# A fused two-layer transformer kernel: the loop over the local-attention layers written out on all engines

## The chip, the cores and the metric

The kernel runs on one core of one Trainium2 chip. The metric is the device time of one execution in microseconds (us), the median of several. The engines named below are PE (TensorE, matrix products and transposes; PEld is its weight load), DVE (VectorE), ACT (ScalarE), POOL (GpSimd) and SP (SyncE, which here only issues DMAs).

## The reference, cut to what matters

Two transformer layers run over an input of 2 sequences of 1024 tokens with 128 features. In each layer an attention and a feed-forward branch read the same normed input, and both are added to the residual. The feed-forward branch of the first layer is itself a small network of six layers of local attention and a gated feed-forward part. The change touches this network alone:

```python
def attn_layer(x, Wqkv, qs, ksc, Wo):
    q, k, v = split(x @ Wqkv, 3)            # 16 heads of 64
    q = rotary(l2norm(q) * qs); k = rotary(l2norm(k) * ksc)
    out = local_attention(q, k, v)          # windows of 32, each also sees the one before
    return out @ Wo
def ffn_layer(x, g, bln, W1, b1, W2, b2):
    xn = layernorm(x) * g + bln
    a, gate = split(xn @ W1 + b1, 2)
    return a * gelu(gate) @ W2 + b2
for i in range(6):
    x = attn_layer(shift_tokens(x), ...) + x
    x = ffn_layer(shift_tokens(x), ...) + x
```

## The kernel before

The program has six stages, one after the other: load and first norm, causal attention (a loop over 8 pairs of heads), the six local layers (`windowed_layers`, from line 624), second norm, capped attention (a loop over pairs of heads) and the experts (a loop over pairs of experts). Each stage writes a separate instruction list for each engine, and the engines meet only at semaphores.

In `windowed_layers` the 2048 tokens are 16 tiles of 128 tokens. The work is laid out in slots. In slot n of a layer, PE projects v, k and q of tile n + 2 (lines 83 to 85: each product is the sum of three, of upper and lower halves), transposes the normed k and q of tile n + 1 (the "hats", line 793) and takes their scores (line 815, 64 small matmuls), transposes the probabilities of tile n (line 793), multiplies them with the values of the window (line 833, 64 small matmuls behind one dummy at line 828) and projects out (line 922). ACT moves results out of PSUM and takes exponentials, squares and gelu. DVE does the rotary products (lines 1117 and 1120), row maxima, sums and residuals. POOL adds the rotary halves (line 1267), takes the power of the norms (line 1279) and scales (line 1284). The feed-forward part for a group of four tiles is spread over the four slots after it. Matmuls on fp32 run as two passes: the 8 of line 922 stand in the trace as 16, the 64 of line 815 as 128.

The six layers follow each other without a pause: the last four slots of a layer are slots 16 to 19 of the layer's own count, in which the first tiles of the next layer are already projected. On each engine the code has three parts: an opening with slots 0 to 3 of layer 0, written out; a loop of five turns, each with slots 4 to 19 (16 slots); and a closing with slots 4 to 19 of the last layer, written out. Semaphores only count up. Inside the loop, the number that a wait compares with depends on the turn, so it is worked out in a register ahead of the wait (in the listings `REGISTER_ALU`, or `ISA` where several such steps are fused). In the opening and the closing the numbers are constants. In all three parts the same Python function `slot(region, layer, n)` issues the work; `layer` is a register value in the loop and a number outside it. The helper `turns.number` gives the semaphore count at which a turn of the two shared PSUM banks `psC` is over.

SP issues, for each tile, ten transfers that gather the window's values (`windows`), and near the start of each turn the 1536 KB of the next layer's projection weights (`load_raw`).

The loop's lines are 739 (SP), 934 (PE), 1088 (ACT), 1250 (DVE) and 1345 (POOL). Its end on each engine is a register step and a compare-and-branch back to the loop's head; on PE they stand under line 934. The loop of the causal attention ends in the same way under line 368. As built, the loop's body on PE has 3431 instructions here and 407 there.

Of the kernel before, what the change touches and what calls it, by code (L numbers as in the profile page):

```python
# [31 lines left out]
LAYERS = 6  # L32
# [586 lines left out]
def windowed_layers(nc, m, d):  # L619
# [9 lines left out]
    with ExitStack() as ctx:  # L629
# [50 lines left out]
        with nc.Block() as block:  # L680
            @block.vector
            def _(dve):

                nc.vector.memset(KT[:, :, :, :], 0.0).then_inc(o_ps, 1)
                nc.vector.memset(v[:, :, :, :], 0.0).then_inc(o_ps, 1)
# [15 lines left out]
        def tile(layer, n):  # L701

            return START + layer * NT + n
# [6 lines left out]
        @block.sync  # L710
        def _(sp):
            def load_raw(layer):
                sp.dma_start(w_raw[:, :], d["b_wqkv"][bass.ds(layer, 1)].rearrange("l d f -> (l d) f")).then_inc(raw_in, 16)

            def load_wo(layer):
                sp.dma_start(wo[:, :, :], d["b_wo"][bass.ds(layer, 1)].rearrange("l p h d -> (l p) h d")).then_inc(wo_in, 16)

            def load_ffn(layer):
                sp.dma_start(w1[:, :], d["b_w1"][bass.ds(layer, 1)].rearrange("l d f -> (l d) f")).then_inc(ffn_in, 16)
                sp.dma_start(w2[:, :, :], d["b_w2"][bass.ds(layer, 1)].rearrange("l p c d -> (l p) c d")).then_inc(ffn_in, 16)  # L720
                sp.dma_start(cols[:, :], d["b_cols"][bass.ds(layer, 1)].rearrange("l p c -> (l p) c")).then_inc(ffn_in, 16)

            def windows(layer, n):
                u = n % 2
                sp.wait_ge(v_ready, tile(layer, n) + 1)
                sp.wait_ge(o_ps, tile(layer, n) + 1)
                for e in range(2):
                    h = 64 * e
                    sp.dma_start(win[h:h + 32, u, 0, :], v[P - WIN:P, 1 - u, e, :]).then_inc(win_in[u], 16)
                    sp.dma_start(win[h + 32:h + 64, u, 0, :], v[0:WIN, u, e, :]).then_inc(win_in[u], 16)  # L730
                    for w in range(1, P // WIN):
                        sp.dma_start(win[h:h + 64, u, w, :], v[WIN * (w - 1):WIN * (w + 1), u, e, :]).then_inc(win_in[u], 16)

            load_raw(0)
            load_ffn(0)
            load_wo(0)
            for n in range(6):
                windows(0, n)
            with sp.Fori(0, LAYERS - 1) as layer:
                sp.wait_ge(w_split, START + 3 * layer + 3)  # L740
                load_raw(layer + 1)
                sp.wait_ge(table_done, START + 8 * layer + 8)
                sp.dma_start(m.rot_scale[:, :, :], d["rot_scale"][bass.ds(layer + 1, 1)].rearrange("l a f -> (l a f)")
                             .partition_broadcast(P).rearrange("p (a f) -> p a f", f=DH)).then_inc(scale_in, 16)
                for n in range(6, 22):
                    windows(layer, n)
                    if n == 17:
                        sp.wait_ge(tr_ps, turns.number("body", layer, 15, "w", "all"))
                        load_wo(layer + 1)
                sp.wait_ge(tr_dve, turns.number("body", layer, 19, "Y", "dve"))  # L750
                load_ffn(layer + 1)
            for n in range(6, NT):
                windows(LAYERS - 1, n)
            sp.wait_ge(ss_done, START + 2 * LAYERS * NT)
            sp.dma_start(m.x[:, :, :], d["x"].rearrange("(t p) d -> p t d", p=P)).then_inc(x_in, 16)
            sp.wait_ge(x_in, START + 16)
            sp.wait_ge(raw_in, START + LAYERS * 16)
            sp.wait_ge(wo_in, START + LAYERS * 16)
            sp.wait_ge(ffn_in, START + LAYERS * 48)
            sp.wait_ge(scale_in, START + (LAYERS - 1) * 16)  # L760
            sp.wait_ge(win_even, START + LAYERS * NT * 80)
            sp.wait_ge(win_odd, START + LAYERS * NT * 80)
# [3 lines left out]
        def _(pe):  # L766
# [164 lines left out]
            scores("first", 0, -1)  # L931
            for n in range(4):
                slot("first", 0, n, ffn=False)
            with pe.Fori(0, LAYERS - 1) as layer:
                for n in range(4, 20):
                    slot("body", layer, n)
            final = LAYERS - 1
# [5 lines left out]
        def _(act):  # L943
# [141 lines left out]
            exponential(0, 0)  # L1085
            for n in range(4):
                slot("first", 0, n, ffn=False)
            with act.Fori(0, LAYERS - 1) as layer:
                for n in range(4, 20):
                    slot("body", layer, n)  # L1090
            final = LAYERS - 1
# [5 lines left out]
        def _(dve):  # L1097
# [104 lines left out]
            def slot(region, layer, n, project_next=True, scores_next=True, ffn=True, attend=True):  # L1202
                f = n % 4 if ffn else None
                split = n == 13 and region == "body"
                if 0 < n <= NT or n > 0 and region == "body":
                    residual(region, layer, n - 1)
                if f == 2:
                    gated(region, layer, n - 1, 0)
                if f == 3:
                    gated(region, layer, n - 1, 2)  # L1210
                if attend:
                    row_sums(layer, n)
                if project_next:
                    rotate(layer, n + 2, "k", "cos")
                    rotate(layer, n + 2, "k", "sin")
                    norms(layer, n + 2, "k")
                    if split:
                        weights_lo(layer + 1, "v")
                        weights_lo(layer + 1, "k")
                if f == 0:  # L1220
                    ffn_statistics(region, layer, n)
                if f == 2:
                    gated(region, layer, n, 1)
                if attend:
                    weighted(region, layer, n)
                if project_next:
                    norms(layer, n + 2, "q")
                    rotate(layer, n + 2, "q", "cos")
                if f == 0:
                    ffn_offsets(layer, n)  # L1230
                if f == 3:
                    ffn_out(region, layer, n)
                if project_next:
                    rotate(layer, n + 2, "q", "sin")
                    if split:
                        weights_lo(layer + 1, "q")
                if scores_next:
                    subtract_maximum(region, layer, n + 1)
# [8 lines left out]
            subtract_maximum("first", 0, 0)  # L1247
            for n in range(4):
                slot("first", 0, n, ffn=False)
            with dve.Fori(0, LAYERS - 1) as layer:  # L1250
                for n in range(4, 20):
                    slot("body", layer, n)
            final = LAYERS - 1
# [5 lines left out]
        def _(pool):  # L1259
# [82 lines left out]
            normed(0, 0, "k", START + 3)  # L1342
            for n in range(-1, 4):
                slot("first", 0, n, ffn=False, shifted=False)
            with pool.Fori(0, LAYERS - 1) as layer:
                for n in range(4, 20):
                    slot("body", layer, n)
            final = LAYERS - 1
# [815 lines left out]
```

## Time and profile before

| | |
|---|---|
| median of 3 runs | 3581.77 us (3581.05 to 3584.75) |
| the profiled execution | 3574.24 us, of which its span is 3572.5 us |
| mean granted clock of TensorE | 0.966 |
| busy over the span | PE 87%, DVE 71%, POOL 68%, PEld 56%, ACT 57% |
| local layers, opening to closing | from about 750 to 2540 us of the span |

In the stretches of the local layers, the 40 slices of the page show PE at 8 or 9 tenths busy and POOL at 8 or 9. PE's granted clock is at 9 or more nearly everywhere there, with one slice at 7 ahead of the layers. The page's chain of work that ended last reaches back only into the experts, so what bounds the local layers has to be read from the waits and the timeline of that stretch. In these views, a matmul's idle time before it stands in brackets or in the waits' list with what ended it; "issue" means that the engine waited for nothing that the profile shows, that is, for its own next instruction.

### The profile page before, as it was taken

To read this page: it belongs to the slowest core of one execution; us is meant where nothing else is said; L and a number is where in the kernel's file an instruction comes from. 1 tells how busy PE (TensorE), PEld (TensorE's weight loads), DVE (VectorE), ACT (ScalarE), POOL (GpSimd) and SP (SyncE) were. 2 spreads that over 40 slices of the span, in tenths; PEclk is the share of its full clock that TensorE was granted. 3 is DMA by queue.
4 is the path that set the end of the run, shared out by engine and by line. 5 is a ranking of instruction groups with operands and counts; after the bars stand their busy time and mean duration, and the time that the engine had idled before them with its cause. 6 is when DMAs were issued, how large, how long until landed. Compare 5 with 4: busy or idle time off the path is not lost. (4 is left out here: it accounts for less than half of the span.)

```text
span 3572.5 us, 100226 instructions
## 1 busy us (share of the span) xinstructions
PE 3113.9 (87%) x39684; PEld 2005.0 (56%) x39684; DVE 2524.8 (71%) x3465; ACT 2023.5 (57%) x3078; POOL 2442.1 (68%) x1621
## 2 busy tenths in 40 slices
PE   5988998958998988898899898889559999999899
PEld 2444444447766766676676676667334444444387
DVE  3776667747786777677677677777447777777677
ACT  2555555536665666566565566666226666666533
POOL 3444444459998898899799899888227777777600
PEclk8999999979999999999999999999869999999999
DMA  1000000023222222322222222222000000000001
GB/s 41 6 5 7 5 5 5 5 64 83 61 67 76 64 58 67 87 61 66 77 61 65 78 66 57 67 68 61 25 3 4 3 3 3 3 3 3 7 18 29
DMA packets 87061, 137.48 MB, mean 38 GB/s; under 512 B 19761, under 2 KB 33969, under 8 KB 85809
## 3 DMA queue, kind: packets, MB, share of 16 engines
q1 hardware_dynamic: 86704, 132.31, 13.8%
q8 instruction: 275, 4.51, 0.5%
q14 instruction: 82, 0.66, 0.1%
HBM read 30.53 MB, written 1.05 MB: 9 GB/s over the span
## 5 line engine op out<-in xcount | busy, mean ns | idle before, releaser
L1267 POOL TENSOR_TENSOR b_t<-b_t 128x1024 f32<-128x1024 f32 x192 | 456.0, 2375 | 171.3 <-DVE b_t L1120 169.1
L1279 POOL TENSOR_TENSOR b_rn<-b_ss,minus_half 128x16 f32<-128x16 f32 x192 | 561.7, 2925 | 6.1
L486 POOL TENSOR_TENSOR a_prob<-a_prob,a_scale 128x1024 f32<-128x1024 f32 (+1 forms) x192 | 278.2, 1466 | 408.4 <-DVE a_scale L537 207.4
L1284 POOL TENSOR_TENSOR b_hat<-b_t,b_rn 128x1024 f32<-128x1024 f32 x192 | 365.3, 1902 | 8.4
L1715 ACT ACTIVATE c_prob<-c_psS 128x2048 f32<-128x2048 f32 x128 | 240.4, 1878 | 215.4 <-DVE c_pairs L1825 135.0
L437 ACT ACTIVATE a_prob<-a_psS,a_nmax 128x512 f32<-128x512 f32 (+3 forms) x384 | 219.3, 579 | 119.7 <-DVE a_nmax L511 119.7
L1755 POOL TENSOR_TENSOR c_acc<-c_acc,c_pairs 128x1024 f32<-128x1024 f32 x96 | 228.1, 2377 | 82.9 <-DVE c_pairs L1825 82.9
L793 PE MATMUL b_psC<-ident,b_hat 128*128 128x128 f32 x1536 | 239.4, 286 | 38.6 <-ACT b_hid L1022 16.5
L1596 PE MATMUL c_psS<-c_Q,c_K 64*128 64x512 f32 x1032 | 259.5, 621 | 3.8 <-ACT c_prob L1715 3.6
L1607 PE MATMUL c_psO<-c_prob,c_V 128*64 128x512 f32 x1024 | 246.3, 601 | 13.5 <-DVE c_heads L1814 13.5
L511 DVE TENSOR_REDUCE a_nmax<-a_psS 128x2 f32<-128x1024 f32 (+1 forms) x193 | 183.3, 950 | 99.6 <-PE a_psS L312 77.7
L1718 ACT ACTIVATE c_prob<-c_prob 128x2048 f32<-128x2048 f32 x128 | 244.6, 1911 | 4.1
L1127 DVE TENSOR_REDUCE b_ss<-x 128x16 f32<-128x1024 f32 x192 | 232.0, 1208 | 15.1 <-ACT x L956 15.1
L793 PEld LDWEIGHTS b_psC<-ident,b_hat 128*128 128x128 f32 x1536 | 172.7, 143 | 109.4 <-ACT b_KT L960 36.0
L83 PE MATMUL b_psA<-b_w_hi,b_xs_hi 128*128 128x512 f32 x384 | 183.7, 478 | 43.0 <-POOL b_xs_lo L1295 21.7
L922 PE MATMUL b_psC<-xnT,b_wo 128*128 128x128 f32 x1536 | 199.2, 282 | 14.6 <-issue 13.9
L1117 DVE TENSOR_TENSOR b_t<-b_psB,rot 128x1024 f32<-128x1024 f32 x96 | 117.6, 1225 | 130.9 <-ACT x L956 127.4
L324 PE MATMUL a_psT<-ident,a_prob 128*128 128x128 f32 x1182 | 174.9, 282 | 36.0 <-ACT a_probT L418 27.3
L922 PEld LDWEIGHTS b_psC<-xnT,b_wo 128*128 128x128 f32 x1536 | 183.5, 193 | 35.7 <-issue 28.3
L965 ACT ACTIVATE b_prob<-b_prob 128x1024 f32<-128x1024 f32 x96 | 101.5, 1058 | 176.5 <-DVE b_prob L1137 176.2
L1133 DVE TENSOR_REDUCE b_mx<-b_psD 128x16 f32<-128x1024 f32 x96 | 117.5, 1224 | 117.5 <-PE b_psD L815 117.4
L1825 DVE TENSOR_TENSOR c_pairs<-c_prob 128x1024 f32<-128x1024 f32 x96 | 193.1, 2012 | 0.0
(242 smaller groups left out, 7871.8 us busy)
## 6 DMA issues: line engine op xcount, KB each, us to landing
b_win<-b_v SPq DMA_DIRECT2D x576, 128.0 KB
b_win<-b_v SPq DMA_DIRECT2D x384, 64.0 KB
b_w_raw<-in_b_wqkv SPq DMA_DIRECT2D x6, 1536.0 KB, 7.1
b_wo<-in_b_wo SPq DMA_DIRECT2D x6, 512.0 KB, 3.5
e_w_gu<-in_e_gate_up SPq DMA_DIRECT2D x18, 128.0 KB, 2.1
b_w<-in_b_w SPq DMA_DIRECT2D x6, 341.0 KB, 3.2
a_wb<-in_a_wqkv SPq DMA_DIRECT2D x9, 192.0 KB, 2.4
a_wa<-in_a_wqkv SPq DMA_DIRECT2D x9, 192.0 KB, 2.4
```

The costliest lines, as they stand in the source:

```text
L486: nc.gpsimd.tensor_tensor(prob[:, i % 4, :, c * CH:c * CH + n], prob[:, i % 4, :, c * CH:c * CH + n], spread(scale[:, i % 2, c, :], 2, n), ...
L793: last = nc.tensor.transpose(dst[:, j * P:(j + 1) * P], src(j), m.ident[:, :])
L922: mm = nc.tensor.matmul(dst[:, 0:P], wo[:, hp, :], OT[:, hp, :], start=hp == 0, stop=hp == PAIRS - 1)
L1127: nc.vector.tensor_reduce(ss[:, x, :], sq[:, x, :].rearrange("p (h f) -> p h f", f=DH), AX.X, ALU.add)\
L1267: nc.gpsimd.tensor_tensor(t1[:, x, :], t1[:, x, :], t2[:, x, :], ALU.add).then_inc(pchain, 1)
L1279: nc.gpsimd.tensor_tensor(rn[:, x, :], ss[:, x, :], m.minus_half[:, 0:H], ALU.pow).then_inc(pchain, 1)
L1284: nc.gpsimd.tensor_tensor(hat[:, u, 1 - x, :].rearrange("p (hp e f) -> p e hp f", e=2, f=DH), t1[:, x, :].rearrange("p (e hp f) -> p e hp ...
L1596: last = nc.tensor.matmul(psS[:, k, e, :], K[h, keys], Q[h, b * S + qh * QW:b * S + (qh + 1) * QW], start=True, stop=True)
L1607: last = nc.tensor.matmul(psO[64 * e:64 * e + 64, :], V[:, b * TB + 2 * kp + k, 64 * e:64 * e + 64], prob[:, i % 2, k, e, :], start=kp == ...
L1715: nc.scalar.activation(prob[:, i % 2, :, :, :], psS[:, :, :, :], ACT.Tanh, scale=1.0 / SOFTCLAMP)\
L1718: nc.scalar.activation(prob[:, i % 2, :, :, :], prob[:, i % 2, :, :, :], ACT.Exp, scale=SOFTCLAMP * DH ** -0.5).then_inc(exp_done, 1)
L1755: nc.gpsimd.tensor_tensor(a, a, pairs[:, i % 2, :, :], ALU.add).then_inc(sum_done, 1)
```

## The change

On all five engines the Fori loop over the five turns becomes a Python `range`, so the five turns are written out, and `layer` is a number everywhere. All else stays.

```diff
-            with sp.Fori(0, LAYERS - 1) as layer:
+            for layer in range(LAYERS - 1):
                 sp.wait_ge(w_split, START + 3 * layer + 3)
                 load_raw(layer + 1)
...
-            with pe.Fori(0, LAYERS - 1) as layer:
+            for layer in range(LAYERS - 1):
                 for n in range(4, 20):
                     slot("body", layer, n)
...
-            with act.Fori(0, LAYERS - 1) as layer:
+            for layer in range(LAYERS - 1):
...
-            with dve.Fori(0, LAYERS - 1) as layer:
+            for layer in range(LAYERS - 1):
...
-            with pool.Fori(0, LAYERS - 1) as layer:
+            for layer in range(LAYERS - 1):
```

Operations, transfers and their order are the same on every engine; what goes are the register steps and the branches, and waits that compared with a register now compare with a constant. Counted in the built programs with fp32 matmuls as two passes of a weight load and a multiplication, one turn holds 10,947 instructions on PE before (5304 loads, 5304 multiplications, 339 others) and 10,802 after (194 others).

PE at the end of a turn, before: the scores, the last output projection, and then the branch.

```order
L815 MATMUL b_psD<-b_KT,b_QT 32x64 x64
L788 REGISTER_ALU
L918 REGISTER_ALU
L922 MATMUL b_psC<-xnT,b_wo 128x128 x8
L934 REGISTER_ALU
L934 COMPARE_AND_BRANCH
```

PE at the head of the turn, to which the branch goes back: two rows of fused register steps, and the projection of v in the next slot (`b_psA`).

```order
L934 ISA
L771 ISA
L83 MATMUL b_psA<-b_w_hi,b_xs_hi 128x512
L84 MATMUL b_psA<-b_w_hi,b_xs_lo 128x512
L85 MATMUL b_psA<-b_w_lo,b_xs_hi 128x512
```

PE at the same place after the change, between two turns.

```order
L815 MATMUL b_psD<-b_KT,b_QT 32x64 x64
L922 MATMUL b_psC<-xnT,b_wo 128x128 x8
L83 MATMUL b_psA<-b_w_hi,b_xs_hi 128x512
L84 MATMUL b_psA<-b_w_hi,b_xs_lo 128x512
L85 MATMUL b_psA<-b_w_lo,b_xs_hi 128x512
```

The matmuls stand as they stood; the register steps, the branch and the loop's head between them are gone.

POOL in the first slot of a turn, with the semaphores that each row waits for: the split of the shifted input (`b_xs_lo`), the add (`b_t`) and the scaling (`b_hat`), before.

```order
L1294 TENSOR_TENSOR b_xs_lo<-xaT,b_xs_hi 64x512 [waits b_xs_upper]
L1295 TENSOR_TENSOR b_xs_lo<-xaT,b_xs_hi 64x512
L1266 ISA [waits b_xs_ready]
L1267 TENSOR_TENSOR b_t<-b_t 128x1024 [waits b_rot_done]
L1317 ISA
L1283 REGISTER_ALU [waits b_tr_ps]
L1284 TENSOR_TENSOR b_hat<-b_t,b_rn 128x2x8x64 [waits b_pchain]
```

The same place after.

```order
L1294 TENSOR_TENSOR b_xs_lo<-xaT,b_xs_hi 64x512 [waits b_xs_upper,b_pchain]
L1295 TENSOR_TENSOR b_xs_lo<-xaT,b_xs_hi 64x512
L1267 TENSOR_TENSOR b_t<-b_t 128x1024 [waits b_rot_done,b_xs_ready]
L1284 TENSOR_TENSOR b_hat<-b_t,b_rn 128x2x8x64 [waits b_pchain,b_tr_ps]
```

The same waits are there; a second wait of an operation, which stood on a register step, now stands on an instruction that only waits (the listing adds it to the operation's row).

## Rows read from the trace of the kernel before

**Rows 1.** Engines' busy time, one turn: window, us, busy, clock, DMA share, GB/s
```profile
1141.00:1438.00 297.00, 263.62 (x5354) 203.73 (x5337) 222.66 (x257) 181.25 (x271) 262.68 (x181) 0.99 0.26 69
```

**Rows 2.** PE's waits in the loop, 845 to 2330: total us, times, longest us
```profile
PE b_psD L833 <- issue: 42.4, 30, 1.9
PE b_psD L815 <- issue: 28.2, 23, 1.7
PE b_psA L83 <- issue: 14.5, 4, 4.1
...
PE b_psC L922 <- issue: 12.3, 11, 1.8
```

**Rows 3.** Branch instructions of PE, lines 934 and 368: ns min/median/max, first, last
```profile
L934 PEldq COMPARE_BRANCH  x5: 83/4876/5582, 1141.5 to 2329.5; - x5
```
```profile
L368 PEldq COMPARE_BRANCH  x8: 76/208/240, 142.3 to 719.4; - x8
```

**Rows 4.** PE's timeline around the first branch: start us, us, operation, [idle before]
```profile
1141.37 2.05 PE L922 MATMUL b_psC<-xnT,b_wo 128*128 128x128 f32 x16
1147.18 0.72 PE L83 MATMUL b_psA<-b_w_hi,b_xs_hi 128*128 128x512 f32 x1 [3.76 <-issue]
...
1155.71 0.17 PE L828 MATMUL b_psD<-identb 128*128 128x1 bf16 x1
```

**Rows 5.** The same place where the loop has ended and no jump follows
```profile
2329.33 2.05 PE L922 MATMUL b_psC<-xnT,b_wo 128*128 128x128 f32 x16
...
2338.09 0.17 PE L828 MATMUL b_psD<-identb 128*128 128x1 bf16 x1
```

**Rows 6.** The same two rows at the second, third and fourth branch
```profile
1437.39 2.05 PE L922 MATMUL b_psC<-xnT,b_wo 128*128 128x128 f32 x16
...
1451.13 0.17 PE L828 MATMUL b_psD<-identb 128*128 128x1 bf16 x1
...
1733.96 2.05 PE L922 MATMUL b_psC<-xnT,b_wo 128*128 128x128 f32 x16
...
1748.66 0.17 PE L828 MATMUL b_psD<-identb 128*128 128x1 bf16 x1
...
2033.96 2.05 PE L922 MATMUL b_psC<-xnT,b_wo 128*128 128x128 f32 x16
...
2048.69 0.17 PE L828 MATMUL b_psD<-identb 128*128 128x1 bf16 x1
```

**Rows 7.** PE's busy time, granted clock and DMA share around the first branch
```profile
1141.37:1147.18 5.81, 2.05 (x23) 1.00 0.94 302
1147.18:1155.71 8.53, 7.80 (x34) 0.80 0.18 67
```

**Rows 8.** PE's timeline in the slot after, inside the small matmuls
```profile
1159.11 0.32 PE L833 MATMUL b_psD<-b_win,b_probT 64*32 64x64 f32 x8 [1.88 <-issue]
...
1166.07 0.48 PE L815 MATMUL b_psD<-b_KT,b_QT 64*32 64x64 f32 x33 [0.65 <-issue]
```

**Rows 9.** DMA queue that carries PE's instructions, 1141.5 to 1438: packets, MB, share
```profile
q8 instruction: 45, 0.74, 1.0%
```

**Rows 10.** PE's waits in the closing, 2330 to 2520
```profile
PE b_psD L815 <- issue: 5.3, 3, 1.9
...
PE b_psD L833 <- issue: 2.0, 2, 1.0
PE b_psC L922 <- issue: 1.6, 1, 1.6
```

**Rows 11.** Waits of POOL and of DVE in the loop, 845 to 2330
```profile
POOL b_t L1267 <- DVE b_t L1120: 143.4, 61, 7.4
```
```profile
DVE xbT L1163 <- issue: 12.7, 4, 5.1
```

**Rows 12.** POOL line 1284 in the loop, 845 to 2330, then closing, 2330 to 2500
```profile
L1284 POOL TENSOR_TENSOR b_hat<-b_t,b_rn 128x1024 f32<-128x1024 f32 x161 | 306.3, 1902 | 6.3
```
```profile
L1284 POOL TENSOR_TENSOR b_hat<-b_t,b_rn 128x1024 f32<-128x1024 f32 x19 | 36.2, 1903 | 1.4
```

## The prediction

> **What bounds the kernel now.** I first read the busy time of one turn of the loop: in 297 us PE is busy for 263.6 us and POOL for 262.7 us, the others far less [rows 1]. Two engines are near full, so the waits have to tell which one sets the pace. POOL's only large wait is for DVE, 143.4 us in five turns [rows 11]; DVE and ACT in turn wait for PE's results, and in the list of PE's own waits no wait for POOL appears. PE's list [rows 2] is led by "issue": in the loop PE stood 42.4 us ahead of line 833, 28.2 us ahead of line 815, 14.5 us ahead of line 83 and 12.3 us ahead of line 922 with nothing else to wait for, 97.4 us in all. PE is therefore the bound of this stretch, and what bounds PE beyond its own work is mostly the arrival of its instructions.
>
> This idle time is of two kinds. The first is the jump back. The four waits at line 83 (4.1 us at most) stand where the loop starts again, and the branch of line 934 takes 4.9 us (median) when it is taken, but 0.083 us when the loop ends [rows 3]. The branch of the causal attention's loop takes 0.21 us [rows 3]; that body has 407 built instructions and this one 3431. So it is the long body that makes the jump dear: its head is no longer at hand and has to be brought in again. The second kind lies inside straight code: PE halts in the middle of 64 equal small matmuls, 8 records ahead of their end in one place, 33 in the next [rows 8]. One turn brings 45 packets of PE instructions [rows 9] for 10,947 instructions, one packet for about 243. I read the halts as places where a packet ends inside the densest code: 64 small matmuls, each of two passes of load and multiplication, are 256 instructions, more than one packet, in a row.
>
> **The change part by part.** *The jump.* I measure from the start of the last output projection (line 922) to the dummy matmul at line 828 in the next slot, which is the same work with and without a jump. Without one it takes 2338.09 - 2329.33 = 8.76 us [rows 5]. With one it takes 1155.71 - 1141.37 = 14.34 us [rows 4], and at the other three 13.74, 14.70 and 14.73 us [rows 6]. The sum of the four is 57.51 us, and less 4 x 8.76 it is 22.5 us. It is more than the 14.5 us of idle time: the granted clock stood at 1.00 up to the jump and at 0.80 in the 8.53 us after it [rows 7], that is, part of that stretch ran at the lower of the two levels (1.2 instead of 2.4 GHz) after PE had stood for 3.76 us [rows 4]. The change removes the branch, and with it both. I take all of it, -22.5 us, since nothing shows that it is given back: from one line 828 to the next, the turns with a jump inside take 295.4, 297.5 and 300.0 us, and the one without takes 2338.09 - 2048.69 = 289.4 us [rows 4 to 6]. That is 8.2 us less than their mean, more than the 5.6 us of one jump. Against the 8.2 us, four jumps would be worth 33 us; the 2.6 us beyond the jump are other stretches at the lower clock and halts in straight code, which I keep for the range.
>
> The Trainium skill ("Runtime: NRT & Kernel Launch", section on instruction fetch mechanics) says the same of a jump, that a taken branch to a place outside the fetched window stalls until it is fetched; but it also says that crossings in straight code are mostly hidden because instructions are issued more slowly than they are brought. The trace differs on the second point, with 82.9 us of halts in straight code [rows 2]. By the page alone the written-out code would have no instruction waits left, and the sum would be 3581.8 - 22.5 - 82.9 = 3476 us. The closing is straight code already and halts for 8.9 us in 190 us [rows 10], so I give that time no chance.
>
> *Halts in straight code.* They stay, as the code must still be brought: 42.4 + 28.2 + 12.3 = 82.9 us in the 80 slots of the loop, 1.04 us a slot, in 64 halts of 1.3 us [rows 2]. But they move. In the loop each turn has the same packet ends; written out, a turn is 145 instructions shorter, and the ends fall elsewhere in each turn. The nearest rows are the closing, which is straight code with constants: 5.3 + 2.0 + 1.6 = 8.9 us in 190 us, or, with 1485 / 80 = 18.6 us a slot, 10.2 slots and 0.87 us a slot [rows 10]. With that rate 80 slots halt for 70 us, a gain of 13; with the loop's own rate the gain is 0. I take half, -7 us, as some ten slots are a small sample. Below nothing: if one more packet end in each turn met dense code, +6.5 us.
>
> *Waits with constants.* On PE 145 of 10,947 instructions a turn go. They are issued while earlier matmuls run, and no wait of PE but the halts is put down to issue [rows 2]. I cost this at nothing; the matmuls ahead hide it, and without that cover it would be a gain only. On POOL a second wait becomes an instruction of its own: idle time ahead of line 1284 is 6.3 us for 161 in the loop and 1.4 us for 19 in the closing [rows 12], 39 ns against 74 ns, so 160 x 35 ns = 5.6 us more on POOL. POOL has 143.4 us of waits for DVE [rows 11] to take it from: nothing on the path, and 5.6 us if POOL were the bound. DVE's and SP's register steps go likewise, hidden by the waits for PE. At each jump DVE stood up to 5.1 us for its own instructions too [rows 11]; that stood beside PE's stop and goes with it, not in addition.
>
> What is late next, where PE no longer stops: its waits of a few tenths for ACT, and then POOL's 262.7 us a turn [rows 1], still over 20 us below the turn's new length.
>
> **The sum.** For the profiled execution: 3574.2 - 22.5 - 7 = 3544.7 us. That execution lies 7.5 us under the median of the runs shown (3581.8), and I carry the difference over: 3581.8 - 29.5 = 3552 us.
>
> **The rivals.** *Only the jumps go.* The packet ends meet dense code as often as before: 3581.8 - 22.5 = 3559 us. For it speaks that dense code is spread over every slot, so any shift meets about as much of it; against it the closing's lower rate [rows 10].
>
> *Straight code halts as rarely as the closing, all through:* 22.5 + 13 = 35.5 us less, 3546 us.
>
> *The jump's wait only changes its name.* At the start of each turn the 1536 KB of weights are on their way, and the DMA engines were 0.94 busy during the stop [rows 7]. If the next packet of straight code is as late under that load, PE still stands there, and up to the 14.5 us of idle time stay: 3574 us with all of it, near no change if the lower clock comes back as well. Against it: straight code asks for its packet while the one before is still being worked on, and the projections that come first in a slot are few, long instructions [rows 4], not the dense code.
>
> *Slower.* The packet ends of the new code meet the small matmuls at worse places. Each slot has two such groups, 160 in the loop, and 64 halts now. At 1.3 us each, 22.5 us are used up by 17 more halts, 81 in all; with 20 in each turn, 100 in all, the time is +36 x 1.3 = 47 us less 22.5, or 3606 us. For it: every turn gets its own set of ends, none of them chosen. Against it: five differing turns average, and the closing has fewer.
>
> *No branch is removed, or the code is not what it says:* the listing shows the branch gone, so I give this no chance.
>
> **How the numbers follow.** Forecast with part of the halts gone, 3552: 0.52. Only the jumps, 3559: 0.26. Closing's rate, 3546: 0.12. The wait stays under the load, 3574 to no change: 0.06. Slower, 3606: 0.04. A measurement of this kernel tells about 0.2% (7 us) from no change. The first three are faster by more than that (0.90); of the fourth I count 0.01 as faster and 0.05 as within it. So faster 0.91, same 0.05, slower 0.04. The range reaches from 3538 (33 us by the turn without a jump, and the closing's rate for part of the rest) to 3568 (the jumps alone, with one more halt in each turn, and some noise).
>
> **What would show it.** Right: in the profile after, no branch of line 934; between line 922 and line 828 at the turns' borders about 8.8 us; no wait of line 83 for "issue" beyond a few tenths; lines 833, 815 and 922 still waiting for "issue", 65 to 85 us over the five turns; packets of PE's instructions about as many as before. Wrong: an "issue" wait of 2 us or more at line 83 where the weights are loaded (the fourth case), more than 80 halts in straight code (the slower case), or PE waiting for POOL, which would mean that the second engine near full has taken over.

## The result, and the profile after

The changed kernel takes 3522.52 us (median of 6 runs, 3513.39 to 3536.3), the kernel before 3581.41 us beside it (6 runs, 3573.25 to 3584.75): a ratio of 0.9843, interval 0.9816 to 0.987. It is faster by 59 us, twice the 29.5 us forecast, and below the range (3538 to 3568).

The profiled execution after takes 3517.56 us, 56.7 less than before's. I cut both traces at PE's first projection of each turn. The five turns went from 1481.2 to 1429.2 us, so 52.0 of the 56.7 us lie where the change is; the opening ends 1.6 us earlier and the closing is 2.0 us shorter. The two rows are the windows view of those turns: window, its length, then busy time (and instructions) of PE, PEld, DVE, ACT and POOL, granted clock, DMA share, GB/s. Of before:

```profile
849.90:2331.10 1481.20, 1320.80 (x26522) 1020.03 (x26521) 1109.11 (x1276) 906.89 (x1355) 1320.06 (x903) 0.98 0.26 69
```

and of after:

```profile
848.30:2277.50 1429.20, 1286.21 (x26523) 1008.27 (x26522) 1110.33 (x1276) 901.81 (x1355) 1318.35 (x902) 0.99 0.27 71
```

DVE, ACT and POOL do the same work in the same time; only PE's column fell. PE's waits in those turns after (engine, line, releaser: total us, times, longest), which answer to [rows 2]:

```profile
PE b_psD L815 <- issue: 30.3, 20, 2.0
PE b_psC L793 <- ACT b_hid L1022: 20.4, 38, 1.4
PE b_psC L793 <- ACT b_KT L960: 19.2, 57, 0.3
PE b_psC L793 <- DVE xnT L1152: 14.7, 14, 1.6
PE b_psC L793 <- ACT b_probT L960: 14.7, 20, 0.7
PE b_psC L793 <- ACT b_QT L960: 13.0, 44, 0.5
PE b_psD L833 <- issue: 11.2, 9, 1.6
...
PE b_psC L922 <- issue: 5.3, 6, 1.5
PE b_psC L793 <- issue: 3.9, 5, 1.2
```

The wait of line 83 for its instructions (14.5 us) is gone. The waits for instructions in straight code fell from 82.9 to 30.3 + 11.2 + 5.3 + 3.9 = 50.7 us, nearly all of it at line 833, 42.4 to 11.2. The waits for ACT and DVE rose, from 60 to 91 us in all, and PE's busy time fell by 34.6 us; these two nearly cancel. By an estimate some 20 us of the fall in busy time is the clock: 58 us of the turns ran at the lower level before (the 0.98 in the row), 17 us after, and at half the clock each costs half its length. At the four borders the busy time fell by 8 us (22.5 less the 14.5 of idle time).

The first border between two turns after, as PE's timeline (start us, us, operation), answers to [rows 4]:

```profile
1131.40 2.05 PE L922 MATMUL b_psC<-xnT,b_wo 128*128 128x128 f32 x16
1133.21 0.48 PE L83 MATMUL b_psA<-b_w_hi,b_xs_hi 128*128 128x512 f32 x1
...
1140.14 0.17 PE L828 MATMUL b_psD<-identb 128*128 128x1 bf16 x1
```

and its window, which answers to [rows 7]:

```profile
1133.21:1140.14 6.93, 6.20 (x37) 5.00 (x36) 5.29 (x7) 5.45 (x8) 6.57 (x5) 1.00 0.79 279
```

1140.14 - 1131.40 = 8.74 us instead of 14.34, without a stop and at the full clock, though the DMA engines are 0.79 busy. The four borders sum to 35.0 us instead of 57.5.

POOL's wait for DVE shrank to make room, from 143.4 us [rows 11], and line 1284 stood a little longer, from 6.3 us [rows 12]: after, in the wait view and in the view by line (last number: idle time before it):

```profile
POOL b_t L1267 <- DVE b_t L1120: 89.9, 43, 6.3
```
```profile
L1284 POOL TENSOR_TENSOR b_hat<-b_t,b_rn 128x1024 f32<-128x1024 f32 x161 | 306.3, 1903 | 11.5
```

### The profile page after: what moved, and what is told of

Same layout as the page of the kernel before. It is cut to its first block and busy times, and to the rows that moved or that the text cites. A ratio compares the mean times of both kernels' runs of the same rounds, so it can differ in the third digit from the quotient of the medians.

```text
span 3515.7 us, 97141 instructions
## 1 busy us (share of the span) xinstructions
PE 3077.9 (88%) x39684; PEld 1992.7 (57%) x39684; DVE 2528.3 (72%) x3465; ACT 2018.2 (57%) x3078; POOL 2441.8 (69%) x1621
## 5 line engine op out<-in xcount | busy, mean ns | idle before, releaser
L1755 POOL TENSOR_TENSOR c_acc<-c_acc,c_pairs 128x1024 f32<-128x1024 f32 x96 | 228.2, 2377 | 82.9 <-DVE c_pairs L1825 82.9
L793 PE MATMUL b_psC<-ident,b_hat 128*128 128x128 f32 x1536 | 229.6, 280 | 58.5 <-ACT b_hid L1022 23.0
L324 PE MATMUL a_psT<-ident,a_prob 128*128 128x128 f32 x1182 | 173.9, 281 | 36.2 <-ACT a_probT L418 27.4
L922 PEld LDWEIGHTS b_psC<-xnT,b_wo 128*128 128x128 f32 x1536 | 187.1, 197 | 26.6 <-issue 19.1
L815 PE MATMUL b_psD<-b_KT,b_QT 64*32 64x64 f32 x12288 | 160.1, 226 | 35.7 <-issue 35.7
```

What stands on the lines that cost most here:

```text
L793: last = nc.tensor.transpose(dst[:, j * P:(j + 1) * P], src(j), m.ident[:, :])
L922: mm = nc.tensor.matmul(dst[:, 0:P], wo[:, hp, :], OT[:, hp, :], start=hp == 0, stop=hp == PAIRS - 1)
L1755: nc.gpsimd.tensor_tensor(a, a, pairs[:, i % 2, :, :], ALU.add).then_inc(sum_done, 1)
```

## How the halts were counted

A halt here is idle time of PE in straight code that the waits' list puts down to "issue". Numbering PE's instructions in the built program and laying them over the traced matmuls shows where a halt stands. The page's queue row after is

```profile
q8 instruction: 263, 4.31, 0.5%
```

16.4 KB a packet. In every kernel here, each halt over 0.5 us in lines 815, 833 and 922 stands where the instruction's number leaves 12 to 15 when divided by 256. So a packet holds 256 instructions (the prediction's 243 came from 45 packets in a turn; PE passes only 43 packet ends in one), and a halt is a packet end at which the next one is not there. The transfers in the traces bear this out: of the 665 halts at packet ends in the five turns of all 14 traces, 641 end 1.1 to 1.7 us after a packet of that queue has landed; of the 2315 ends without a halt, PE passes 182 in such a time after a landing. A group of 64 small matmuls is 256 instructions too: each group contains one packet end, and the question is only where. In before 30 of the 80 ends in line 833 fell into the last 16 of the group's 128 records, and all 30 halted, 1.41 us each. After, 10 fell there and 8 halted. A slot in the loop has about 684 instructions, three slots 2052, eight packets 2048: the loop came back to nearly the same places slot after slot, and the same ones in each turn.

The table has, for all kernels, the five turns of the profiled execution, the halts at packet ends in them (idle time over 0.4 us; jumps not counted), and the four borders, from line 922 to line 828, where 35.0 is the value without a stop. Three groups of runs (the two shifts of the loop with the bad and good places; "all but PE written out" and "PE alone" with "after, 48 ahead" and "waits in the slots"; the other four) shared a chip each. There the kernel before took 3571.1, 3569.4 and 3574.6 us, so kernels of different groups are compared by their ratios. The ratios are those on record and differ by up to 0.003 from what the medians give. Kernels with the same instructions on PE have halts within 1.1 us of each other.

| kernel | time, us | ratio to before | turns | halts | borders |
|---|---|---|---|---|---|
| before | 3581.4 | 1 | 1481.2 | 82.7 | 57.5 |
| after | 3522.5 | 0.9843 (0.9816 to 0.987) | 1429.2 | 52.3 | 35.0 |
| loop, 48 ahead | 3563.9 | 0.9979 (0.9966 to 0.9992) | 1466.8 | 78.7 | 61.5 |
| loop, 80 ahead | 3545.2 | 0.9929 (0.9906 to 0.9952) | 1453.6 | 64.7 | 53.1 |
| loop, chosen places | 3586.5 | 1.0026 (1.0012 to 1.004) | 1479.6 | 68.1 | 53.2 |
| all but PE written out | 3560.6 | 0.9978 (0.9964 to 0.9991) | 1476.0 | 82.4 | 57.7 |
| PE alone written out | 3539.8 | 0.9927 (0.9907 to 0.9947) | 1450.7 | 51.3 | 52.4 |
| PE and ACT | 3530.4 | 0.9862 (0.9836 to 0.9887) | 1437.5 | 52.0 | 36.1 |
| PE, ACT and DVE | 3523.0 | 0.984 (0.9817 to 0.9862) | 1432.6 | 51.2 | 34.9 |
| after, 48 ahead | 3515.2 | 0.986 (0.9844 to 0.9876) | 1426.3 | 50.9 | 35.0 |
| after, waits in the slots | 3534.1 | 0.9912 (0.9896 to 0.9929) | 1445.3 | 75.0 | 35.0 |
| after, bad places | 3553.5 | 0.9944 (0.9923 to 0.9965) | 1442.1 | 58.6 | 35.0 |
| after, good places | 3504.9 | 0.9812 (0.9793 to 0.9832) | 1416.1 | 42.3 | 35.3 |
| after, finer table | 3531.9 | 0.9855 (0.9825 to 0.9884) | 1444.2 | 62.4 | 35.0 |

## Experiments: the places of the packet ends

The theory (A) was: the written-out kernel gained more than forecast because its packet ends are spread over the groups, while the loop's stood at the worst places. The rival (B): the halts belong to the loop, with its register steps and its jump, wherever the packets end. Where the expectations give halts by theory, they come from a table of halts by line and place.

**Shifting the loop.** Satisfied waits (for a count that the semaphore has long passed) ahead of PE's first projection move all of PE's later instructions by a fixed number. As built, 96 of them are 48 instructions; 160 were put in for 80.

```diff
+            for _ in range(96):
+                pe.wait_ge(w_split, START)
             for n in range(2):
                 for what in "vkq":
                     project(0, n, what)
```

> The loop as before, with 48 instructions that only wait for something long past put ahead of PE's first matmul of the local layers, so that every packet of PE's instructions ends 48 instructions earlier in the code. Theory A (the halts come from where packets end inside the small matmuls): the loop's five turns halt about 30 us in lines 833, 815 and 922 instead of 82.9, the time is 3581 - 45 = 3536 us (3525 to 3550), with the four jumps still there (14 us of waits ahead of line 83). Theory B (the halts come from register steps or from waits on registers): halts stay at about 83 us and the time at 3581 us, within 7.

> The same with 80 instructions instead of 48. Theory A: the packet ends come back near the bad places, halts of about 72 us, the time 3571 us (3560 to 3580). Theory B: no change from 3581 us. If more instructions ahead of the layers cost time by themselves, this one is slower than the one with 48 by a few us and both are slower than before.

Measured: 0.9979 and 0.9929, 7 and 26 us faster, in the reverse order of what A's table had; with 48 ahead 78.7 us of halts are left, near B's 83. PE's waits for instructions with 80 ahead:

```profile
PE b_psD L833 <- issue: 27.7, 23, 1.9
PE b_psD L815 <- issue: 18.8, 15, 1.8
PE b_psC L922 <- issue: 18.4, 17, 2.0
```

64.9 us instead of 82.9, with the loop, its jump and all its register steps in place. So with 80 ahead the places matter, and B alone falls; but A's table, drawn from the two first kernels, was no good guide to which places: with 48 ahead, 15 of 20 ends at records 80 to 95 of line 833 halted, with 80 ahead none of 10.

**The written-out kernel at bad and at good places.** Some 650 instructions of satisfied waits in front of the slots (0 to 14 a slot), once at the worst, once at the best places by the table; 91 and 4 more stand ahead of the first projection. The table `STEPS` and those are left out here.

```diff
+                    for _ in range(2 * STEPS[n if region == "first" else 16 * layer + n]):
+                        pe.wait_ge(w_split, START)
                     project(layer, n + 2, "v")
```

> The written-out code, with 656 waiting instructions (0 to 14 ahead of each slot on PE) placed so that the packets end late in the groups of small matmuls as often as that allows. Theory A: halts of about 86 us in the five turns instead of 52.2, the time 3522 + 35 = 3557 us (3545 to 3575), which is about the time before less the jumps alone (3581 - 22.5 = 3559). Theory B: as written out, 3522 us, and the 656 steps at most add their own time.

> The written-out code, with 634 waiting instructions (0 to 14 ahead of each slot on PE) placed so that the packets end early in the groups of small matmuls or outside them. Theory A: halts of about 31 us instead of 52.2, the time 3522 - 18 = 3504 us (3492 to 3516). Theory B: no gain; like the run with 656 steps at the bad places.

Measured: 3553.5 and 3504.9 us, 49 us apart with 656 and 634 instructions added in the slots. The times are A's, but the halts are not: 58.6 us where A had 86, and 42.3 where it had 31. At the bad places 27 of the 80 ends in line 833's group stood in its last 16 records, nearly the 30 of before, but only 13 of them halted. So the place alone does not decide. The groups of lines 815 and 833 (823 and 841 here) wait for instructions, at bad places

```profile
PE b_psD L823 <- issue: 43.0, 29, 1.9
...
PE b_psD L841 <- issue: 17.0, 13, 1.9
```

and at good ones

```profile
PE b_psD L823 <- issue: 24.5, 17, 2.0
...
PE b_psC L801 <- issue: 7.5, 13, 1.1
...
PE b_psD L841 <- issue: 1.1, 1, 1.1
```

The profiled executions are 37.6 us apart, 26.0 in the five turns and 11.8 in the closing, which was shifted too; of the 26.0 the counted halts are 16.3. What the rest is, these runs do not show. The second kernel is the fastest of all, 66 us under the kernel before on its chip. Against the plain change, 0.9812 to 0.9843, the intervals just overlap, and the two did not run side by side.

**A common shift of the written-out kernel.** The same 48 instructions as in the first edit, ahead of the changed kernel.

> The written-out kernel with the same 96 waits (48 instructions) ahead of PE's first projection that made the loop 7 us faster. Theory A (a packet end costs by its place in a group of 64 small matmuls; written out, the places are spread over all of the group in five turns, so that a common shift changes little): halts in the groups of lines 815, 833 and 922 about 50 us, against 47 in the written-out kernel; time 3525 us, from 3512 to 3538. Theory C (the shift itself, by later starts or another phase of the DMA queues, is what made the loop faster): about 7 us less, 3515 us, with the halts unchanged. Theory B (the register steps of the loop are part of the cost of a halt): as A.

Measured: 50.9 us of halts against 52.3, turns 2.9 us shorter, ratio 0.986 against 0.9843. A shift alone changes next to nothing where the ends are spread already; that the shift by itself is faster (C) is not shown: the time is C's 3515 us, but on a chip where the kernel before took 12 us less than on the first.

**The number of instructions, with the ends spread.** Two satisfied waits at each of PE's waits for a free bank in the turns: 180 more instructions a turn as built, about where the loop had its register steps (145 more).

```diff
                 emptied = turns.emptied(region, layer, n, name)
+                if region == "body":
+                    for _ in range(2):
+                        pe.wait_ge(w_split, START)
```

> The written-out kernel with two further waits, on a semaphore that is long satisfied, at each of PE's waits in the slots: about as many instructions, at the same places, as the loop's register steps had. Theory A (place of the packet end alone): about 59 us of halts in the groups, 12 more than written out, 3535 us. Theory B (instructions that do no work inside a packet shorten the time in which the next is brought, so halts come earlier in the group and last longer): 75 us of halts or more, packet ends at records 80 to 111 of line 833 halting in most cases, 3550 us or more. Theory C (instructions on PE cost by themselves): the time rises with the halts unchanged.

Measured: 3534.1 us and 75.0 us of halts. The halts are B's. The time is 18.9 us above the shifted kernel of the same chip, between the 13 us that A gave over the changed kernel and the 28 or more that B gave. PE's waits for instructions (lines 833, 815, 922, 793 and 854 stand 3 lower):

```profile
PE b_psD L836 <- issue: 33.1, 26, 2.0
PE b_psD L818 <- issue: 28.3, 22, 2.0
...
PE b_psC L925 <- issue: 5.3, 5, 1.7
PE b_psC L796 <- issue: 2.9, 3, 1.2
...
PE b_psC L857 <- issue: 1.2, 1, 1.2
```

70.8 us instead of 50.7. The ends are as evenly spread as in the changed kernel (13 of 80 in line 833 fell into the last 16 records), but at records 96 to 111 now all 10 halted, where 1 of 11 did without the waits. So A is only part of it: instructions that do little work, standing next to dense code, make a packet end dear. Of the 30.4 us by which the change cut the halts, 22.7 come back with these waits, which are a quarter more than the 145 that the change took out; the share of the 145 alone is not measured. The turns grew by 16.1 us only; what took up the rest was not followed.

**What the places stand for.** From all 14 traces I took the time that PE's last two packets had lasted at each of the 2940 packet ends in the turns, halts in between counted in; ends just behind a jump are left out. Under 8 us, 204 of 220 ends halted, and the mean over all 220 is 1.29 us. From 8 to 13 us, 441 of 1178 halted, with 0.47 us in the mean over all. From 13 us up, 9 of 1542. Each trace shows these three steps by itself, loop or not. So I read a halt as PE using up its packets faster than they come; the last records of a group of small matmuls are where the packet just used was the shortest. Why the ends between 8 and 13 us divide, and what a packet waits for on its way, no run here tells.

**Choosing by a finer table.** Before I had that count I tried the table of places once more, in steps of 8 records, for the loop (189 satisfied waits ahead, 121 in a turn) and for the written-out kernel (642).

> The kernel before, all engines in their loops, with satisfied waits on PE: 189 instructions ahead of the first projection and 121 within a turn, ahead of the slots, so that the packet ends of the loop stand where a table of halts by place, drawn from the four runs with PE's loop, is lowest. Theory A (place decides, in a loop too): 41 us of halts in the five turns instead of 84, the jump's cost unchanged; 3528 us, from 3518 to 3540. Rival (the loop's halts come from its register steps or from its jump, not from the places): 3565 us or more.

> The written-out kernel with 642 satisfied waits of PE ahead of its slots, chosen by a finer table of halts by place (drawn from five runs with PE written out). Theory A: 32 us of halts in the five turns instead of 52, 4 less than with the coarser table; 3501 us, from 3493 to 3508. Rival (the table is at its limit, since each slot has two to three packet ends that must fall somewhere): no change from the coarser table, 3505 us.

Both missed. The loop takes 3586.5 us where A had 3528; the rival had 3565 or more, but its reason does not hold either, as the halts fell from 82.7 to 68.1 us with the loop in place. In the loop:

```profile
PE b_psA L83 <- issue: 32.8, 21, 3.1
PE b_psD L836 <- issue: 19.4, 15, 2.0
PE b_psC L928 <- issue: 16.6, 10, 2.1
...
PE b_psD L818 <- issue: 14.2, 10, 1.7
PE b_psC L796 <- issue: 10.8, 10, 1.8
```

In the groups (lines 836 and 818) 33.6 us are left of 70.6, but the output projection and the transposes (928 and 796) now halt for 27.4 instead of 12.3, and the added instructions cost 18 us themselves: line 83 waits 32.8 instead of 14.5 us, since up to 30 of them stand in a row ahead of the projections. The 189 ahead delay the first turn by about 6 us. Written out, 3531.9 us where A had 3501 and the rival 3505:

```profile
PE b_psD L841 <- issue: 20.5, 15, 1.9
...
PE b_psC L932 <- issue: 17.5, 13, 2.1
...
PE b_psD L823 <- issue: 13.6, 9, 1.9
PE b_psC L862 <- issue: 10.9, 7, 1.9
```

62.5 us, where the table had 32: ends that were moved out of the groups halt just behind them, at lines 932 and 862 (922 and 854). That fits the time of the last two packets, which a table by place does not know. That the first table gave a good kernel and the finer one a poor one was partly luck.

## Experiments: whose jump it is

**PE alone, and all but PE.** In the kernel before, only PE's loop is written out; in the changed kernel, only PE's loop is put back.

```diff
-            with pe.Fori(0, LAYERS - 1) as layer:
+            for layer in range(LAYERS - 1):
```

> The kernel before with the loop of PE alone written out; POOL, DVE, ACT and SP keep theirs with registers. Theory A (all of the gain is in how PE gets its instructions; PE's stream is that of the written-out kernel): 3525 us, from 3515 to 3535. Rival (the other engines' jumps and register steps hold PE up too): between the two kernels, 3540 us or more, with PE's waits for DVE, ACT or SP longer at the turns' borders.

> The written-out kernel with PE alone keeping its loop and its register steps. Theory A: the time of the kernel before, within 7 us, with four jumps of about 5 us on PE and 80 us or so of halts. Rival (other engines' share): faster by 15 us or more.

PE alone takes 3539.8 us, the rival's number: the halts are those of the changed kernel (51.3 against 52.3 us), but the borders take 52.4 us, nearly as before. PE still stops there, four times, now for ACT:

```profile
PE b_psA L83 <- ACT b_v L950: 10.8, 4, 4.2
```

At the first border, ACT's timeline (start us, us, operation, [idle before]) shows why:

```profile
1137.45 1.06 ACT L965 ACTIVATE b_prob<-b_prob 128x1024 f32<-128x1024 f32 x1 [3.66 <-DVE b_prob L1137]
1143.55 1.02 ACT L950 ACTIVATE b_v<-b_psA 128x1024 f32<-128x1024 f32 x1 [5.04 <-issue]
```

and PE's beside it:

```profile
1139.38 1.03 PE L793 MATMUL b_psC<-ident,b_prob 128*128 128x128 f32 x8
1144.62 0.80 PE L83 MATMUL b_psA<-b_w_hi,b_xs_hi 128*128 128x512 f32 x1 [4.21 <-ACT b_v L950]
```

ACT jumps too, stands 5.0 us for its instructions, and empties `psA` late, into which the next projection goes. In before PE's own stop of the same length lay beside it and, as I read the two traces, hid it. The lower clock follows as well: the stretch from there to line 828 has 0.70 in the windows view.

```profile
1144.62:1153.18 8.56, 8.21 (x159) 6.71 (x159) 7.12 (x15) 6.40 (x11) 5.04 (x5) 0.70 0.04 11
```

Not every engine stops at its jump. In the trace of before, the four times from the branch to the head of the loop are 4.8 to 5.7 us on PE, 5.2 to 6.3 on ACT and 3.1 to 6.1 on DVE, but 0.3 us on POOL and on SP. A turn has 10,947 instructions on PE, 546 on ACT and 500 on DVE, against 333 on POOL and 216 on SP. PE's short loop, 955 counted in the same way, cost 0.2 us. So in these loops it is the longer bodies that stop, as the prediction read it from PE's two loops; the length from which on it does is not shown and need not be the same on all.

With all but PE written out the gain is 0.2%, and PE's jump and its halts, 82.4 us in all, are those of before:

```profile
PE b_psD L833 <- issue: 41.2, 30, 1.9
PE b_psD L815 <- issue: 30.6, 25, 2.1
...
PE b_psA L83 <- issue: 14.5, 4, 4.3
```

**ACT and DVE beside PE.**

> The kernel before with the loops of PE and ACT written out; POOL, DVE and SP keep theirs. With PE's loop alone written out ACT stood 5.0 us at its own jump and PE waited 4.2 us for ACT's b_v at line 950 at each turn's border. Theory J1 (the jump's stall is on every engine, the next late one after ACT is DVE, which then stands 5 us and is late with the row maxima or b_t): PE still stops at the borders, now for DVE; between 3525 and 3540 us. Theory J2 (ACT's was the only other jump on PE's path): the written-out kernel's time, 3520 us, with PE's waits at the borders under 1 us.

> As the one above, with DVE's loop written out too; only POOL and SP jump. J1: 3520 us, that of the written-out kernel, as POOL, whose only large wait is for DVE, has 90 us of slack. If POOL's jump holds PE up: 3530 us or more, with waits of 3 us or more for POOL's b_hat or b_xs at the borders.

With ACT the borders fall to 36.1 us, and with DVE to 34.9; the medians are 3530.4 and 3523.0 us, the last that of the changed kernel, with POOL and SP still in their loops. With PE and ACT written out, PE's waits for DVE in the turns are

```profile
PE b_psC L793 <- DVE xnT L1152: 19.5, 15, 1.7
...
PE b_psC L793 <- DVE xbT L1163: 2.1, 2, 1.1
```

and with DVE too

```profile
PE b_psC L793 <- DVE xnT L1152: 16.1, 14, 1.6
```

5.5 us less, and the turns are 4.9 us shorter. So DVE may be next in line, as J1 had it, but with waits of 1.0 to 1.5 us behind the border and not of several us at it. The difference is small: the intervals of the two ratios overlap, and the turns of the last kernel and of the changed one, with the same borders, differ by 3.4 us themselves. POOL's jump costs nothing that these runs can tell, which fits its 0.3 us.

## Why the prediction was wrong, step by step

- **What bounds the kernel:** right. PE's column alone changed, POOL's wait for DVE gave way, and no wait for POOL stands in PE's list after.
- **The jump, -22.5 us:** right in size and kind. The four borders went from 57.5 to 35.0 us, and the stop and the lower clock went together. That "nothing shows that it is given back" holds for a reason that I had seen only for DVE: ACT and DVE stop at their own jumps too, and the change removes these with PE's. With PE alone written out, 17.4 of these 22.5 us come back; writing out ACT as well removes 16.3 of them.
- **Halts in straight code, -7 us:** this is the term that failed. It measured -30.4 us by the count at packet ends (-32.2 by the wait view), 2.3 times the better end of -13. The working took the closing's 0.87 us a slot as the best rate that straight code would have; the changed turns have 50.7 / 80 = 0.63. The closing was a sample of ten slots, and I said so, but I did not let the range follow. What the term lacked is that a halt depends on how long the last packets lasted, not only on how many packet ends meet dense code.
- **Waits with constants, 0 us:** wrong on PE, and it is the same miss. I costed the 145 removed instructions a turn by their own time. 180 empty waits a turn put in about the same places bring 22.7 us of halts; I read this as a packet that carries them being used up sooner. The step should have tied the two terms: fewer instructions beside the dense code mean longer packets there.
- **POOL's extra instructions, +5.6 us off the path:** 6.3 to 11.5 us at line 1284, +5.2, and off the path as said.
- **The sum:** -22.5 - 30.4 = -52.9 us against -52.0 measured in the turns. That it comes out so close is partly luck, as two other terms cancel. Of the 34.6 us by which PE's busy time fell, about 8 are in the -22.5 already (the jump cost 14.5 us of idle time, the rest is busy time). The other 26.6 us stand against +31 us of waits for ACT and DVE. Line 793, the transposes, has most of both: its busy time fell from 416.3 to 396.2 us, its waits for ACT and DVE rose from 53.8 to 82.0. Why they trade so is not shown.
- **The rivals:** that the jump's wait stays under the load of weights is refuted (no wait at line 83, 8.74 us at a border with the DMA engines 0.79 busy); the slower case too (40 halts, not more than 80). Placed badly, the written-out kernel gives up more than half of its gain, but its halts rise only from 52.3 to 58.6 us, so more halts are not shown to be the reason. The Trainium skill's rule ("Runtime: NRT & Kernel Launch", instruction fetch mechanics) that crossings in straight code are mostly hidden holds by number, as 171 of 211 packet ends after have no halt; the other 40 cost 52.3 us.

## What to carry to other kernels

Where an engine's waits for its own instructions stand in straight code, look at how long its packets last there: instructions without work (register steps, separate waits) beside the densest code brought more halts here, and an edit elsewhere that shifts the code moved this kernel's time by up to tens of us. A loop over a long body stopped PE, ACT and DVE at the jump, each by itself; write it out on all engines that stop and are near the path, or the stop only changes its owner.

## What the runs showed of the hardware that was not expected

- Instructions came in packets of 256 (16.4 KB); PE halted at 204 of 220 packet ends when its last two packets had lasted under 8 us, at 9 of 1542 when they had lasted 13 us or more.
- A halt ended 1.1 to 1.7 us after a packet of PE's instructions had landed, in 641 of 665 cases.
- 180 empty waits a turn, 1.7% of PE's instructions, raised the halts from 52.3 to 75.0 us; 113 to 123 a turn ahead of the long projections instead gave 42.3 to 62.4 us, by place.
- The jump back stopped DVE, ACT and PE (500, 546 and 10,947 instructions in a turn) for 3 to 6 us; on POOL and SP (333 and 216) it took 0.3 us, and in PE's loop of 955 instructions 0.2 us.
- There was more time at the lower clock where there were long stops: 38 to 58 us of the turns in the five kernels where PE jumped, 41 us where ACT's jump stopped PE, 10 to 31 us in the other eight, of which 17 us with 75 us of short halts. Only 24 of before's 58 us lie within 25 us behind a jump.
